# Transformer layer with routed experts: earlier issue of the last expert weights, an address read ahead, one reordered ScalarE step, and a later start of the first batch's routing

## The chip, the cores and the metric

The kernel runs on one core of one Trainium2 chip. The metric is device microseconds of one execution; a median of several executions is given. One further execution was profiled, and all rows below come from it.

## The reference

Two sequences of 2048 tokens with 256 features go through one layer: causal attention with 16 heads of 16 features, whose scores are a dot product plus a phase term, then a residual and a layer norm, then a mixture of experts, residual and norm. Cut to what matters:

```python
scores = scores_dot + lam * scores_phase
attn = softmax(where(causal, scores, -inf))
x = layernorm(x + (attn @ v) @ Wo)
gating = softmax(x @ Wg + bg)              # 8 experts, the best 2 of each token
h = silu((x @ W1[e] + b1[e]) * (x @ W3[e] + b3[e]))
y = sum over the 2 experts of gate * (h @ W2[e] + b2[e])
out = layernorm(x + y @ Wf + bf)
```

## The kernel before

The program has five stages, each with its own instruction stream on every engine; the engines meet by semaphores.

**Prepare** makes query, key and value features and stores them in DRAM.

**Attention** (`attend`, L1047) works through 8 quads of 4 heads. A quad covers one sequence in 4 chunks of 512 queries; chunk c has 4, 8, 12 or 16 key blocks, which makes 40 steps a quad and 320 in all. Each step has two score units on TensorE (L1162), an exponential of 128x1024 on ScalarE (L1221) and a sum of values on TensorE (L1181). The exponentials of a step lie in one of six places of the tile `probs`. Before a chunk's scores can start, the largest score of each of its rows must be known: TensorE computes score tiles for this (`Maxima.send`, L275), VectorE reduces them (L285, L288), joins them (L294), TensorE turns the result into a row (L300), VectorE keeps it (L307), and GpSimd places it under the queries by DMA (L315). This is done up to three chunks ahead.

**Routing** is interleaved with attention. Tokens are handled in 8 batches of 512. A batch is divided by its softmax sums, projected by `Wo` (L1583), normed, and its two experts per token are chosen; that is some 45 small VectorE instructions. GpSimd then puts its rows into a DRAM table sorted by expert (L1716, "puts", 8 of 132 KB a batch). Batches 0 to 3 belong to the first sequence and are ready while quads 4 to 7 of attention still run; batches 4 to 7 come in the last quad and after it. SyncE loads each batch (`Routing.load`), and stores its normed rows (`keep_rows`, L1526).

The order of all this is set by `Plan` (L716): it walks through the work with assumed costs and writes one list of events, which every engine follows. `route_due` (L906) says from when a batch's first step may be entered; a batch of the first sequence may start once its attention has arrived in DRAM and a spacing since the last batch is over.

**After the last attention step** the last batch's own quarter of heads is divided in place (L1563, L1565) and moved by SyncE in four small DMAs (`move_own`, L1572) to the other heads' rows; then batch 7 is projected, routed and put. SyncE, after those four DMAs, sends the last expert weights: four blocks of `w2` (1 MB each) into places 0 to 3 of `probs`, `bias1` into places 4 and 5, and `bias3` under the odd quads' queries (2 MB each, one row of DRAM spread over 128 partitions). Then `keep_rows` of batch 7, the last bias, and eight stores of zero rows behind each expert's last row ("pads", L1762, 129 KB each, at an address read from a table by L1761).

**Experts** (L1794) handle 71 tiles of 128 sorted rows. SyncE loads a tile's rows (L1866) from an address that it reads from the table `tile_in` (L1844). Before the first load it waits for the tables, the pads, the edge row and all puts, in this order.

**Finish** (L2018) picks each token's two expert rows, mixes them, turns them (L1392), copies them (ScalarE, `keep_mixed`, L2114), multiplies by `Wf` (L1400), adds the residual (VectorE, L2133), and norms: statistics (L1355 and following), a root on ScalarE (L1376), reciprocal and shift on VectorE (L1381, L1385), the normed rows on ScalarE (L2107). Each engine goes through the 8 batches in a pipeline; in one turn ScalarE norms batch i-4, weighs batch i, copies batch i-1 and takes the root of batch i-3.

Of the kernel before, what the change touches and what calls it, by code (L numbers as in the profile page):

```python
# [143 lines left out]
def at(view, i):  # L144

    if isinstance(i, int):
        return view[i]
    rest = " ".join("bcdef"[:len(view.shape) - 2])
    return view[bass.ds(i, 1)].rearrange(f"o a {rest} -> (o a) {rest}")
# [35 lines left out]
LAST_ROUTE = ROUTE[:1] + [("own_sums",)] + ROUTE[1:]  # L185
FIRST_LOADED, MOVED = 50000, 2500
LOADED, SPREAD, PUT_GAP, PUT = 10000, 125000, 700, 1300
# [588 lines left out]
class Plan:  # L776
# [129 lines left out]
    def route_due(self):  # L906
        if self.routed not in self.arrived or self.routed >= QC and self.group < len(self.groups):
            return None
        if self.at_step:
            return self.due  # L910
        return max(self.due, self.arrived[self.routed], self.started + SPREAD if self.routed < QC else 0)
# [134 lines left out]

def attend(nc, block, small, features, quads, highest, made, out_parts, inv_rows, first_weights, biases, later, routing):  # L1047

    plan = Plan().made()
    with ExitStack() as stack:  # L1050
# [50 lines left out]
        def _(sp):  # L1101
# [21 lines left out]
            for i in range(QC + 1, NCH - 1):  # L1123
                routing.load(sp, i, s_store, s_kept)
                routing.keep_rows(sp, i - 1)
            routing.load(sp, NCH - 1, s_store, s_kept)
            routing.keep_rows(sp, NCH - 2)
            routing.move_own(sp, out_t[:, (CHUNKS - 1) % 2], range(QUAD))
            sp.wait_ge(s_pv, QUADS * STEPS)
            sp.wait_ge(s_scores, QUADS * len(UNITS))  # L1130
            for to, rows in later:
                sp.dma_start(to, rows).then_inc(routing.s_last, 16)
            routing.keep_rows(sp, NCH - 1)
# [661 lines left out]
def experts(nc, block, features, attended, routed, keep, sorted_rows, expert_rows):  # L1795
# [4 lines left out]
    with ExitStack() as stack:  # L1800
# [53 lines left out]
        @block.sync  # L1854
        def _(sp):
            sp.wait_ge(routed.s_tables, 1)
            sp.wait_ge(routed.s_padded, 16 * NE)
            sp.wait_ge(routed.s_edge, 16)
            for i in range(2):
                sp.wait_ge(routed.s_put[i], routed.rows_put)  # L1860

            def load(s, p):
                if since(s, 4):
                    sp.wait_ge(s_xp, s - 3)
                    sp.wait_ge(s_dest, s - 3)
                sp.dma_start(rows[:, p], at(rows_in, entry(sp, tile_in, s, NE * REGION_TILES))).then_inc(s_x[p], 16)  # L1866
            pipelined(sp, SLOT_TILES, [(load, 2)], body=4)
# [145 lines left out]
def finish(nc, block, features, routed, mixed_rows, Wf, x1, weight, expert_rows, out):  # L2013

    with ExitStack() as stack:
# [77 lines left out]
        def _(act):  # L2093
# [16 lines left out]
            def keep_mixed(i, p):  # L2110
# [3 lines left out]
                act.copy(mixed_t[:, p], ps_m[:, :]).then_inc(s_mt, 1)  # L2114
            pipelined(act, NCH, [(normalise, 4), (weigh_first, 0), (keep_mixed, 1), (lambda i, p: norm.root(act, i, eps[:, 0:1]), 3)])

# [26 lines left out]
def program(nc, x, Wq, Wk, Wv, Wo, Wqp, Wkp, lambda_raw, W1, b1, W3, b3, W2, b2, Wg, bg, Wf, bf, out):  # L2143
# [9 lines left out]
    with ExitStack() as stack:  # L2153
# [16 lines left out]
        biases = [(to[:, :].rearrange("p e h -> p (e h)"), rows.rearrange("e h -> (e h)").partition_broadcast(P))  # L2170
                  for to, rows in ((bias2, b2), (bias1, b1), (bias3, b3))]
        attention = ExitStack()
# [8 lines left out]
                         (bias_g[:, :], bg.partition_broadcast(P))] + weight_blocks(w1, W1)  # L2181
        later = weight_blocks(w2, W2) + biases[1:]
        attended = attend(nc, block, att_small, features, quads, highest, made, out_parts, inv_rows, first_weights,
                          weight_blocks(w3, W3) + biases[:1], later, routing)
        attention.close()
        routed = route(nc, block, small, routing, len(later), bf, (tile_expert, tile_in, tile_number, bias_f), sorted_rows)
        mixed_rows = experts(nc, block, features, attended, routed,
# [27 lines left out]
```

## Time and profile before

| what | value |
|---|---|
| median of 3 runs | 1855.59 us (1855.54 to 1859.55) |
| the profiled execution's own time | 1852.48 us |
| its span, first to last instruction | 1850.7 us |
| busy share of the span: PE, VectorE, ScalarE, GpSimd | 92%, 68%, 48%, 19% |
| mean granted TensorE clock, of full speed | 0.967 |
| share of the chain that ended last: PE, ScalarE, VectorE, DMA, issue | 72%, 5%, 5%, 4%, 3% |

Busy shares are means over stages with different limits. Attention runs from about 237 to 1291 us, the experts from about 1338 to 1770, the finish to the end. In the table of 40 equal slices TensorE's busy share is 7 tenths, 1 tenth and 8 tenths in the slices from 1272 to 1411 us, and 9 nearly everywhere in attention.

### The profile page before, as it was taken

What the parts mean: (1) busy time and instruction counts of PE and PEld (TensorE: products, weight loads), DVE (VectorE), ACT (ScalarE), POOL (GpSimd) and SP (SyncE); (2) the same over time, 40 slices, a digit from 0 to 9 for tenths busy, and PEclk for the clock granted to TensorE, in tenths of its full rate; (3) what the DMA queues carried; (4) which work ended last, traced back from release to release, by engine and by line L of the source; (5) the groups of instructions that cost most, each with busy time, mean ns of one, the idle gap of its engine ahead of it and who ended that gap; (6) DMA issues with size and microseconds to landing.
All of it is one profiled execution on the core that took longest, in us unless ns stands there. A gap on an engine that the chain in (4) does not pass through costs nothing.

```text
span 1850.7 us, 28030 instructions
## 1 busy us (share of the span) xinstructions
PE 1694.5 (92%) x8956; PEld 871.3 (47%) x8957; DVE 1266.7 (68%) x3117; ACT 887.9 (48%) x1036; POOL 347.4 (19%) x484
## 2 busy tenths in 40 slices
PE   6999989999999999999999989997189999999955
PEld 3544444444444444444444444442145666666644
DVE  3589887787787877787887767864355555555545
ACT  2876665655555555556565545556111222222235
POOL 0000021121111212212221221223323111111112
PEclk9999979999999999999999989999599999999988
DMA  3465434020020122121220300523821111111153
GB/s 109 159 222 197 162 136 157 7 97 21 20 91 8 52 93 79 64 81 42 87 86 14 107 33 1 178 71 121 291 96 42 45 46 46 46 46 46 43 163 127
DMA packets 105203, 163.30 MB, mean 88 GB/s; under 512 B 11516, under 2 KB 65548, under 8 KB 104712
## 3 DMA queue, kind: packets, MB, share of 16 engines
q1 hardware_dynamic: 89560, 126.63, 20.7%
q0 software_dynamic: 15536, 35.28, 5.7%
q8 instruction: 62, 1.02, 0.2%
q14 instruction: 45, 0.37, 0.1%
HBM read 91.84 MB, written 69.27 MB: 87 GB/s over the span
## 4 chain that ended last, share of the span: by engine, by line
PE 72%; ACT 5%; DVE 5%; DMA 4%; issue 3%; SPq 1%; POOL 0%; DVEq 0%; ACTq 0%; POOLq 0%
PE att_ps_s L1162 22%; PE exp_ps_h L1891 13%; PE att_ps_o L1181 12%; PE att_ps_m L275 10%; PE exp_ps_y L1909 7%; DMA att_sums<-att_out_t 3%; ACT att_probs L1221 3%; DVE att_maxima L285 2%; PE exp_ps_t L1899 2%; PE att_ps_m L1583 1%; PE fin_ps_y L1400 1%; PE exp_ps_x L1880 1%; ACT L1221 0%; PE pre_ps_h L498 0%; PE pre_ps_q L498 0%
## 5 line engine op out<-in xcount | busy, mean ns | idle before, releaser
L1221 ACT ACTIVATE att_probs<-att_ps_s 128x1024 f32<-128x1024 f32 (+3 forms) x640 | 561.9, 895 | 448.1 <-PE att_ps_s L1162 440.7
L1162 PE MATMUL att_ps_s<-att_queries,att_keys 49*128 49x512 f32 (+3 forms) x2560 | 619.6, 555 | 29.6 <-ACT att_probs L1221 22.0
L285 DVE TENSOR_REDUCE att_maxima<-att_ps_m 128x1 f32<-128x512 f32 x768 | 486.9, 683 | 111.3 <-PE att_ps_m L275 107.8
L275 PE MATMUL att_ps_m<-att_keys,att_queries 48*128 48x512 f32 (+3 forms) x1280 | 481.4, 576 | 12.2 <-DVE att_maxima L285 4.9
L275 PEld LDWEIGHTS att_ps_m<-att_keys,att_queries 48*128 48x128 f32 x1280 | 190.3, 185 | 302.0 <-DVE att_maxima L285 149.9
L1162 PEld LDWEIGHTS att_ps_s<-att_queries,att_keys 49*128 49x128 f32 x2560 | 238.3, 189 | 146.4 <-ACT att_probs L1221 102.2
L288 DVE CUSTOM_DVE_ANT_0 att_ps_m<-att_ps_m,att_future 128x128 f32<-128x128 f32 (+3 forms) x512 | 240.9, 512 | 71.4 <-PE att_ps_m L275 70.3
L1181 PE MATMUL att_ps_o<-att_probs,att_values 128*32 128x512 f32 (+3 forms) x2560 | 270.0, 536 | 1.1 <-POOL att_probs L1299 1.1
L1891 PE MATMUL exp_ps_h<-keep_w,exp_rows_t 128*128 x568 | 258.8, 599 | 10.7 <-DVE exp_rows_t L1925 10.7
L1967 ACT ACTIVATE exp_hidden<-exp_product 128x512 f32<-128x512 f32 x71 | 44.8, 631 | 352.1 <-DVE exp_product L1950 352.1
L1299 POOL TENSOR_SCALAR_AFFINE_SELECT att_probs<-att_probs 128x512 f32<-128x512 f32 x128 | 83.2, 650 | 400.5 <-ACT att_probs L1221 400.1
L1891 PEld LDWEIGHTS exp_ps_h<-keep_w,exp_rows_t 128*128 128x128 f32 x568 | 103.3, 192 | 115.9 <-issue 115.9
L1909 PE MATMUL exp_ps_y<-keep_w,exp_hidden_t 128*128 x568 | 134.6, 380 | 1.5 <-ACT exp_hidden_t L1974 1.5
L2006 POOL DMA_INDIRECT expert_rows<-exp_result,exp_dest x71 | 68.2, 961 | 343.0 <-DVE exp_dest L1935 338.7
L1181 PEld LDWEIGHTS att_ps_o<-att_probs,att_values 128*32 128x32 f32 x2560 | 65.9, 109 | 136.8 <-issue 95.2
L315 POOL DMA_DIRECT2D att_queries<-att_max_row x64 | 33.6, 530 | 463.8 <-DVE att_max_row L307 463.5
L1944 DVE TENSOR_TENSOR exp_left<-exp_ps_h,keep_bias 128x512 f32<-128x512 f32 x71 | 49.1, 691 | 88.6 <-PE exp_ps_h L1891 88.6
L1909 PEld LDWEIGHTS exp_ps_y<-keep_w,exp_hidden_t 128*128 128x128 f32 x568 | 102.5, 190 | 13.4 <-issue 2.5
L1946 DVE TENSOR_TENSOR exp_right<-exp_ps_h,keep_bias 128x512 f32<-128x512 f32 x71 | 49.1, 692 | 69.8 <-PE exp_ps_h L1891 69.8
L1716 POOL DMA_INDIRECT sorted_rows<-route_x,route_places x64 | 62.8, 981 | 58.1 <-DVE route_places L1705 40.4
L288 DVE DVE_READ_ACCUMULATOR2_ANT att_maxima<- 128x1 f32 x512 | 72.0, 141 | 0.0
L498 PE MATMUL pre_ps_q<-pre_x_t,pre_weights 128*128 128x512 f32 x128 | 61.8, 617 | 4.5 <-DVE pre_x_t L663 3.7
(194 smaller groups left out, 1390.0 us busy)
## 6 DMA issues: line engine op xcount, KB each, us to landing
att_queries<-q_parts SPq DMA_DIRECT2D x64, 192.0 KB
att_keys<-k_parts SPq DMA_DIRECT2D x64, 192.0 KB
exp_rows<-sorted_rows SPq DMA_DIRECT2D x71, 129.0 KB, 2.3
v_rows<-pre_v_sb SPq DMA_DIRECT2D x8, 1024.0 KB, 4.6
q_parts<-pre_waves SPq DMA_DIRECT2D x16, 512.0 KB, 5.2
k_parts<-pre_waves SPq DMA_DIRECT2D x16, 512.0 KB, 6.2
att_values<-v_rows SPq DMA_DIRECT2D x32, 256.0 KB
keep_w<-in_L_ffn_W_dram SPq DMA_DIRECT2D x4, 2048.0 KB, 16.7
```

The source lines that it names most:

```text
L275: pe.matmul(bank[:, 0:width], self.queries[g % 2][half, c, r, P * q:P * q + P], self.keys[g % 2][half, k, r, 0:width], start=True, stop=Tr ...
L285: dve.tensor_reduce(to, bank[:, 0:width], AX.X, ALU.max).then_inc(self.s_mr, 1)
L288: dve.tensor_tensor_reduce(out=bank[:, 0:width], in0=bank[:, 0:width], in1=self.future[:, CH - width:CH], scale=1.0, scalar=-NO_LIMIT, op0 ...
L498: mm = pe.matmul(out[:, c], weights[:, weight, k, c * P:(c + 1) * P], x_t[:, p, k], start=(k == 0), stop=(k == DK - 1))
L1162: mm = pe.matmul(score_tile(unit, first, last)[:, e], keys[g % 2][half, k // TPC, r, P * (k % TPC):P * (k % TPC) + P].bitcast(F32), querie ...
L1181: mm = pe.matmul(ps_o[VW * h:VW * h + VW, skip:CH], values[g % 2][:, k, VW * h:VW * h + VW], probs[:, step % PROBS, DUO * r + e, skip:CH], ...
L1221: act.activation(probs[:, step % PROBS, DUO * r:DUO * r + DUO, first:last], score_tile(unit, first, last), ACT.Exp, scale=SCALE).then_inc( ...
L1299: pool.affine_select(out=own, in_=own, compare_op=ALU.is_ge, fill=0.0, base=0, pattern=[[0, QUAD], [1, P]], channel_multiplier=-1).then_in ...
L1716: pool.indirect_dma_start(out=self.sorted_rows, out_offset=bass.IndirectOffsetOnAxis(ap=self.places[:, r, tile:tile + 1], axis=0), in_=sel ...
L1891: mm = pe.matmul(ps_h[p][i][:, :], rows_t[:, p, k], of_expert(w[:, k], e), start=(k == 0), stop=(k == DK - 1))
L1909: mm = pe.matmul(ps_y[p][:, :], hidden_t[:, p, k], of_expert(w2[:, k], e), start=(k == 0), stop=(k == HK - 1))
L2006: pool.indirect_dma_start(out=expert_rows, out_offset=bass.IndirectOffsetOnAxis(ap=dest[:, p:p + 1], axis=0), in_=result[:, p], in_offset= ...
```

## The change

It has four parts. `LEAD` holds back the first step of a batch of the first sequence until the next row maxima to be computed belong to a chunk at least two ahead of the one being scored. SyncE sends `bias3` in two parts, and sends the blocks of `w2`, `bias1` and `bias3` each after the wait for the last reader of its place, those with an early last reader ahead of `move_own`. The address of the experts' first tile is read after the wait for the pads and ahead of the wait for the puts. In the finish, ScalarE takes the root ahead of the copy.

```diff
-FIRST_LOADED, MOVED = 50000, 2500
+FIRST_LOADED, MOVED, LEAD = 50000, 2500, 2
 ...
     def route_due(self):
         if self.routed not in self.arrived or self.routed >= QC and self.group < len(self.groups):
+            return None
+        if self.routed < QC and self.at_step == 0 and self.groups[self.group][0] < self.chunk_scored() + LEAD:
             return None
 ...
             routing.load(sp, NCH - 1, s_store, s_kept)
+            sp.wait_ge(s_scores, units_done((QUADS - 1) * STEPS + FIRST[QC - 1]) - len(units_of(0)))
+            sp.wait_ge(s_mr, sum(MAX_TILES[n % QC] for n in range(CHUNKS - 1)))
+            sp.dma_start(*under_queries).then_inc(routing.s_last, 16)
             routing.keep_rows(sp, NCH - 2)
+            last_of = lambda place: max(step for step in range(QUADS * STEPS) if step % PROBS == place)
+            for places, load in sorted(later, key=lambda item: max(map(last_of, item[0]))):
+                if max(map(last_of, places)) < QUADS * STEPS - 2:
+                    sp.wait_ge(s_pv, max(map(last_of, places)) + 1)
+                    sp.dma_start(*load).then_inc(routing.s_last, 16)
             routing.move_own(sp, out_t[:, (CHUNKS - 1) % 2], range(QUAD))
             sp.wait_ge(s_pv, QUADS * STEPS)
             sp.wait_ge(s_scores, QUADS * len(UNITS))
-            for to, rows in later:
-                sp.dma_start(to, rows).then_inc(routing.s_last, 16)
+            for places, load in later:
+                if max(map(last_of, places)) >= QUADS * STEPS - 2:
+                    sp.dma_start(*load).then_inc(routing.s_last, 16)
+            sp.dma_start(*over_keys).then_inc(routing.s_last, 16)
             routing.keep_rows(sp, NCH - 1)
 ...
             sp.wait_ge(routed.s_edge, 16)
+            ahead = entry(sp, tile_in, 0, NE * REGION_TILES)
             for i in range(2):
                 sp.wait_ge(routed.s_put[i], routed.rows_put)
 ...
-            pipelined(act, NCH, [(normalise, 4), (weigh_first, 0), (keep_mixed, 1), (lambda i, p: norm.root(act, i, eps[:, 0:1]), 3)])
+            pipelined(act, NCH, [(normalise, 4), (weigh_first, 0), (lambda i, p: norm.root(act, i, eps[:, 0:1]), 3), (keep_mixed, 1)])
```

`under_queries` is `bias3` of experts 0 to 5, `over_keys` that of experts 6 and 7. The last readers of places 0 to 5 of `probs` are steps 318, 319, 314, 315, 316 and 317 of the 320 (counted from 0).

**SyncE around the end of attention.** Before, from the load of batch 7 on (`keep_w_54` is `w2`, `keep_bias_55` is `bias1`, `keep_bias_52` is `bias3`, L1572 is `move_own`):

```order
L1521 DMA route_x_rows<-in_L_attn_x_dram 128x4x256
L1526 DMA x_kept<-route_x_1722 128x4x256
L1572 DMA route_a_raw<-att_out_t 16x512 x4
L1132 DMA keep_w_54<-in_L_ffn_W_dram 128x8x256 x4
L1132 DMA keep_bias_55<-in_L_ffn_b_dram 128x4096
L1132 DMA keep_bias_52<-in_L_ffn_b_dram 128x4096
L1526 DMA x_kept<-route_x_1722 128x4x256
```

Of the change:

```order
L1533 DMA route_x_rows<-in_L_attn_x_dram 128x4x256
L1131 DMA keep_bias_52<-in_L_ffn_b_dram 128x3072
L1538 DMA x_kept<-route_x_1722 128x4x256
L1137 DMA keep_w_54<-in_L_ffn_W_dram 128x8x256 x2
L1137 DMA keep_bias_55<-in_L_ffn_b_dram 128x4096
L1584 DMA route_a_raw<-att_out_t 16x512 x4
L1143 DMA keep_w_54<-in_L_ffn_W_dram 128x8x256 x2
L1144 DMA keep_bias_52<-in_L_ffn_b_dram 128x1024
L1538 DMA x_kept<-route_x_1722 128x4x256
```

Of 8.4 MB, 5.8 MB now stand ahead of `move_own`, and 2.6 MB behind it.

**TensorE at batch 3, in quad 6.** Before, the projection of batch 3 (L1583) stands while ten rows with maxima tiles of quad 6's last chunk are still to come, and the turn of that chunk's maxima (L300) stands here, behind the batch's last step, directly ahead of the chunk's first scores (the L1162 row of 128x512 at the end):

```order
L1162 MATMUL att_ps_s<-att_queries_65,att_keys_66 128x128 x4
L1181 MATMUL att_ps_o<-att_probs,att_values_67 32x256 x4
L275 MATMUL att_ps_m<-att_keys_66,att_queries_65 128x512 x2
L1181 MATMUL att_ps_o<-att_probs,att_values_67 32x128 x4
L300 MATMUL att_ps_m<-pre_ident,att_neg_max 16x128
L275 MATMUL att_ps_m<-att_keys_69,att_queries_68 128x128 x2
L275 MATMUL att_ps_m<-att_keys_69,att_queries_68 128x256 x2
L275 MATMUL att_ps_m<-att_keys_69,att_queries_68 128x384 x2
L1162 MATMUL att_ps_s<-att_queries_65,att_keys_66 128x512 x2
```

Of the change, where the same turn now stands (`att_keys_69` are the keys of the next quad, so its maxima have begun):

```order
L1174 MATMUL att_ps_s<-att_queries_65,att_keys_66 128x512 x2
L275 MATMUL att_ps_m<-att_keys_69,att_queries_68 128x128 x2
L1174 MATMUL att_ps_s<-att_queries_65,att_keys_66 128x512 x2
L300 MATMUL att_ps_m<-pre_ident,att_neg_max 16x128
L1174 MATMUL att_ps_s<-att_queries_65,att_keys_66 128x512 x2
L1595 MATMUL att_ps_m<-route_wo,route_a_raw 128x264 x8
L1193 MATMUL att_ps_o<-att_probs,att_values_67 32x512 x8
```

The turn now stands ahead of the batch's projection (L1595), and four more steps of the chunk before are scored between it and the scores that need it. Batches 0 and 1 keep their place, batch 2 moves by one step, batches 4 to 7 start up to two steps earlier in the last quad.

**ScalarE in the finish.** Before, in one turn of the steady pipeline:

```order
L2107 ACTIVATE fin_normed<-fin_res,fin_shift,fin_rstd 128x256 x4
L2100 ACTIVATE fin_mixed<-fin_picked,keep_weight 128x256 x4
L2114 COPY fin_mixed_t<-fin_ps_m 128x1024
L1376 ACTIVATE fin_rstd<-fin_moments,route_eps 128x4
L2107 ACTIVATE fin_normed<-fin_res,fin_shift,fin_rstd 128x256 x4
```

Of the change:

```order
L2121 ACTIVATE fin_normed<-fin_res,fin_shift,fin_rstd 128x256 x4
L2114 ACTIVATE fin_mixed<-fin_picked,keep_weight 128x256 x4
L1388 ACTIVATE fin_rstd<-fin_moments,route_eps 128x4
L2128 COPY fin_mixed_t<-fin_ps_m 128x1024
L2121 ACTIVATE fin_normed<-fin_res,fin_shift,fin_rstd 128x256 x4
```

The root and the copy have changed places; the table load ahead of the first root moves with it.

## Rows read from the trace of the kernel before

**Rows 1.** Busy time by stretch, quads 3 to 6: stretch, its length, engines, clock, DMA.

```profile
623.20:752.60 129.40, 126.40 (x830) 59.88 (x830) 101.20 (x276) 74.70 (x88) 30.52 (x50) 1.00 0.24 80
752.60:884.70 132.10, 128.57 (x847) 59.80 (x844) 104.18 (x285) 75.62 (x89) 30.03 (x45) 1.00 0.20 65
884.70:1014.10 129.40, 126.53 (x829) 58.64 (x830) 102.51 (x278) 75.22 (x89) 29.89 (x44) 1.00 0.21 67
1014.10:1151.80 137.70, 130.38 (x831) 60.88 (x831) 103.61 (x283) 75.31 (x89) 29.76 (x44) 0.96 0.14 48
```

**Rows 2.** Timeline of TensorE, 1090 to 1101 us: start, us, instruction, idle before.

```profile
1093.51 0.27 PE L300 MATMUL att_ps_m<-pre_ident,att_neg_max 128*16 128x128 f32 x1 [1.01 <-DVE att_neg_max L294]
...
1097.84 2.08 PE L1162 MATMUL att_ps_s<-att_queries,att_keys 49*128 49x512 f32 x4 [2.25 <-DMA att_queries<-att_max_row]
```

**Rows 3.** Busy time by stretch, the half-clock stretch in quad 6.

```profile
1095.75:1105.99 10.24, 8.15 (x24) 4.04 (x26) 2.95 (x14) 3.33 (x4) 7.71 (x10) 0.50 0.28 97
```

**Rows 4.** Chain that ended last, 1290 to 1302 us: start, us, what.

```profile
1290.85 0.70 DVE att_out_t L1245
...
1296.87 0.61 SPq L1572
...
1298.79 2.13 DMA route_a_raw<-att_out_t
```

**Rows 5.** Chain that ended last, 1315 to 1339 us.

```profile
1319.54 2.90 SPq L1762
...
1327.75 7.23 DMA sorted_rows<-route_zeros
...
1335.04 0.27 SPq L1844
...
1335.76 2.60 DMA exp_rows<-sorted_rows
```

**Rows 6.** DMA issues from 1262.3, 1283, 1311.8, 1324.6 us: count, size, us to landing.

```profile
sorted_rows<-route_x,route_places POOLq DMA_INDIRECT x3, 3.0
...
x_kept<-route_x SPq DMA_DIRECT2D x1, 512.0 KB, 2.9
...
x_kept<-route_x SPq DMA_DIRECT2D x1, 512.0 KB, 18.8
...
sorted_rows<-route_x,route_places POOLq DMA_INDIRECT x1, 9.0
```

**Rows 7.** Busy time by stretch while weights, biases, pads move (last column GB/s).

```profile
1304.00:1314.00 10.00, 2.80 (x25) 2.07 (x23) 7.51 (x38) 5.06 (x8) 0.00 (x0) 0.84 1.13 367
1314.00:1320.00 6.00, 0.00 (x0) 0.00 (x0) 5.48 (x18) 0.00 (x0) 3.31 (x4) 0.50 1.02 432
1325.00:1333.00 8.00, 0.00 (x0) 0.00 (x0) 0.00 (x0) 0.00 (x0) 0.81 (x2) 0.50 1.03 269
```

**Rows 8.** Chain that ended last, 1801 to 1819 us, one turn of the finish.

```profile
1812.39 3.72 PE fin_ps_y L1400 x16
1816.11 0.89 PE fin_ps_m L1392 x8
...
1817.02 1.02 ACT fin_mixed_t L2114
```

**Rows 9.** Timeline of ScalarE, TensorE, VectorE in the finish.

```profile
1797.18 1.01 ACT L2114 COPY fin_mixed_t<-fin_ps_m 128x1024 f32<-128x1024 f32 x1 [3.08 <-PE fin_ps_m L1392]
1798.21 1.28 ACT L1376 ACT_TABLE_LOAD   x1
...
1803.82 0.99 ACT L2114 COPY fin_mixed_t<-fin_ps_m 128x1024 f32<-128x1024 f32 x1
...
1829.62 3.72 PE L1400 MATMUL fin_ps_y<-fin_wf,fin_mixed_t 128*128 128x256 f32 x16 [1.10 <-ACT fin_mixed_t L2114]
1829.80 0.18 DVE L1381 RECIPROCAL fin_rstd<-fin_rstd 128x4 f32<-128x4 f32 x1 [2.14 <-ACT fin_rstd L1376]
...
1834.08 1.22 DVE L2133 TENSOR_TENSOR fin_res<-fin_ps_y,keep_x 128x1024 f32<-128x1024 f32 x1
```

More of the change, by code:

```diff
@@ L1044, in load, with attend @@
                      self.rows_v[row, :, :, g % NQ * QUAD * VW:(g % NQ + 1) * QUAD * VW]).then_inc(arrived, 16)
-def attend(nc, block, small, features, quads, highest, made, out_parts, inv_rows, first_weights, biases, later, routing):
+def attend(nc, block, small, features, quads, highest, made, out_parts, inv_rows, first_weights, biases, later, under_queries, over_keys, routing):
     plan = Plan().made()
@@ L1865, in load @@
                     sp.wait_ge(s_dest, s - 3)
-                sp.dma_start(rows[:, p], at(rows_in, entry(sp, tile_in, s, NE * REGION_TILES))).then_inc(s_x[p], 16)
+                first = ahead if isinstance(s, int) and s == 0 else entry(sp, tile_in, s, NE * REGION_TILES)
+                sp.dma_start(rows[:, p], at(rows_in, first)).then_inc(s_x[p], 16)
             pipelined(sp, SLOT_TILES, [(load, 2)], body=4)
@@ L2170, in program @@
         biases = [(to[:, :].rearrange("p e h -> p (e h)"), rows.rearrange("e h -> (e h)").partition_broadcast(P))
-                  for to, rows in ((bias2, b2), (bias1, b1), (bias3, b3))]
+                  for to, rows in ((bias2, b2), (bias1, b1))]
+        half_3 = lambda part: (bias3[:, part].rearrange("p e h -> p (e h)"), b3[part].rearrange("e h -> (e h)").partition_broadcast(P))
         attention = ExitStack()
@@ L2181, in program @@
                          (bias_g[:, :], bg.partition_broadcast(P))] + weight_blocks(w1, W1)
-        later = weight_blocks(w2, W2) + biases[1:]
+        later = [((k,), load) for k, load in enumerate(weight_blocks(w2, W2))] + [((HK, HK + 1), biases[1])]
+        seen = 2 * (QC - 1)
         attended = attend(nc, block, att_small, features, quads, highest, made, out_parts, inv_rows, first_weights,
-                          weight_blocks(w3, W3) + biases[:1], later, routing)
+                          weight_blocks(w3, W3) + biases[:1], later, half_3(slice(0, seen)), half_3(slice(seen, NE)), routing)
         attention.close()
-        routed = route(nc, block, small, routing, len(later), bf, (tile_expert, tile_in, tile_number, bias_f), sorted_rows)
+        routed = route(nc, block, small, routing, len(later) + 2, bf, (tile_expert, tile_in, tile_number, bias_f), sorted_rows)
         mixed_rows = experts(nc, block, features, attended, routed,
```

## The prediction

> **What bounds the kernel now.** I read the table of 40 slices first: TensorE is busy nearly all through attention and the experts, and idle between them and in the finish. So a gain in attention counts only where TensorE waits or runs at its lower clock, and between the stages only on the chain that ended last.
>
> In attention I cut the trace at the first score matmul of each quad. Quads 3, 4 and 5 take 129.4, 132.1 and 129.4 us and each holds one routing batch; quad 6, with batch 3, takes 137.7 [rows 1]. Its TensorE busy time is above quad 5's by 3.9 us and its idle time by 4.4 (7.3 against 2.9), and only there is the mean granted clock below 1. The timeline shows why: the last chunk's negated maxima are ready only at 1093.5, the row is then placed by DMA, and the first scores start at 1097.84 [rows 2]. From 1095.75 on the granted clock is 0.5 (1.2 of 2.4 GHz) for 10.24 us, 8.15 of them busy [rows 3], which costs half of that, 4.1 us. Idle 4.2 above the three quads' mean (7.3 against 3.1) and 4.1 for the clock make some 8 us.
>
> Between attention and experts I followed the chain. The last value sum ends at 1290.8; own quarter divided and sent by 1296.87 to 1298.79, landed 2.13 us later [rows 4]. Then the projection, norm, choice and places of batch 7 run without a wait for DMA until SyncE writes the pads. One pad's issue is held for 2.90 us, the others take about 0.33; the last is issued at 1327.75 and lands 7.23 later, at 1334.98, and 0.78 after that the first tile's load is issued, which lands in 2.60 [rows 5]. The same small size lands in 2.60 there and 7.23 here; rows of `x_kept` land in 2.9 us in an empty queue and in 18.8 behind the two biases [rows 6]. So the weights and biases, 8.4 MB issued from 1299.5 at 367 to 432 GB/s [rows 7], hold up the pads.
>
> In the finish the chain of a batch is 3.72 projection, 0.89 turn, 1.02 copy and 0.12 issue, 5.75 us, TensorE and ScalarE in turn [rows 8].
>
> **Attention, 8.0 us gained.** `LEAD` moves some 45 VectorE instructions of batch 3 behind the last maxima of quad 6. The turn then has four steps of scores between it and the scores that need it. What is late next is TensorE itself: its work in quads 4 to 7 is the same, only the gap and the low clock go. The moved batch still has to be fitted in, now beside the small tiles of the next quad's first chunks, whose row is turned a whole chunk ahead. Bounds: against quad 4, the slowest like quad, the gain is 5.6; against quad 5, 8.3. The clock's 4.1 and all of quad 6's idle time above quad 5's make 8.5, the upper end. Batch 2 moves by a step; its quad shows no low clock, so I cost it at nothing, and if its cover goes it costs what quad 4 shows above quad 5, 2.7 us. Batches 4 to 7 start earlier by up to two steps, into a stretch that TensorE bounds; nothing.
>
> **Between the stages, 6.0 us gained.** Ahead of the four own DMAs now stand, on SyncE: `bias3` for six experts behind batch 7's load, which lands long before the end; two blocks of `w2` and `bias1` behind waits for steps 314, 315 and 317. The waits hold `keep_rows` of batch 6 not at all (it comes first) and the four own DMAs not before 1296.87, since `bias1` may go about 1 us before the last sum, some 7 us ahead of them. What remains behind them is 2.6 MB, at 367 GB/s 7.1 us, over by about 1309, ahead of the first pad at 1316. So the pads meet an empty queue. Without the held issue (2.90 less 0.33) the last is issued at 1325.2. Landing takes 2.6 (the tile's load) to about 3 (`x_kept` empty): 1327.8 to 1328.2. The last put is issued at 1324.6 and lands after 9.0 us in the queue, puts in a calm stretch after 3.0 [rows 6]: 1327.6. Pads and puts, 2.1 MB in about 9 us, come near the 269 GB/s that such packets reached [rows 7], so I allow 1.5 us more: the wait ends at 1327.8 to 1329.7, I take 1328.5, and 6.5 us are gained.
>
> From this goes what the own DMAs lose. `bias1`, 2.1 MB, takes 4.9 us at 432 GB/s and 7.8 at 269, beside batch 6's puts; issued at about 1289.7, its data run from about 1292 to 1297 or 1300, and the own rows' data would pass at about 1299. I take 0.5 late; bounds 0 and 2.9 (one block of `w2`, 1.05 MB at 367 GB/s, still ahead of it). The address read ahead saves up to the 0.72 between 1335.04 and 1335.76 [rows 5], but only if the puts land last; the pads and the puts come out level, and I take 0. Together 6.0; bounds 2.4 (1334.98 less 1329.7, less 2.9) and 7.9 (1334.98 less 1327.8, plus 0.72). The extra DMA of the halved bias costs an issue beside other waits. The experts themselves keep their pace: nothing in them is touched.
>
> **Finish, 1.6 us gained.** The first root and its table load, 1.28 and 0.30, stand behind a copy that waits 3.08 us for TensorE [rows 9]; ahead of it they lie in that wait. ScalarE is then free one step earlier, and the copy at 1803.82 is set by TensorE's turn, which ended at about 1802.8: 0.95 us. The cycle of 5.75 is not shortened. At the end VectorE waits 2.14 us for a root behind the last copy (at 1829.80), and so starts the last residual at 1834.08, though its projection ended at 1833.34 [rows 9]: 0.7 us more. The copy can be held by a root's 0.30 where ScalarE is late; the earlier batch's statistics are ready by then, so I count nothing. Bounds 0 and 3.3: a low-clock stretch of 3.41 us costs 1.7 in this stage, and may go or not.
>
> **Sum.** 8.0 + 6.0 + 1.6 = 15.6 us. Against the profiled execution's own 1852.48 that gives 1836.9. Its time lies 3.1 below the median of the runs, 1855.59; against that, which is the measure, 1840.0.
>
> **Rivals.**
>
> *The stall only moves.* Batch 3's VectorE work, now behind the turn, makes the next quad's first maxima late. For it: the same work made one chunk late before. Against it: those tiles are small, and a whole chunk of 16 steps lies ahead. Attention gains nothing: 1848.0.
>
> *The own rows wait in the queue.* What the rows show is that 0.5 MB took 18.8 us behind two biases that were issued earlier [rows 6]. If much of the 3 MB or so of `w2` and `bias1` that may go in the last microseconds is still unsent at 1297, the own rows, and all of batch 7 with them, come 4 us later than I took, most of one bias at 432 GB/s (4.9): 1844.0. By the Trainium skill, "DMA: Bandwidth & Descriptors", section "Queues, rings and completion order", each DMA engine takes the descriptors of one issuing queue in ring order, so that small transfers issued after a bias start behind it. The trace agrees: 18.8 against 2.9 us. Against it: by the rates of rows 7 the bias is through about when the own rows come.
>
> *The small parts do nothing.* The pads land last, the finish stays bound by its cycle from the first batch on: no gain in the finish, 1841.6.
>
> *Slower.* The stall of quad 6 comes at each of the last quad's four chunks, because routing behind maxima leaves every row one chunk late: 4 x 8.0 = 32 us lost, against 15.6 gained, 1872.0. It decides where a turn stands behind the last scores of the chunk before it; in the order of the change none of the last quad's does, so this needs VectorE to run far behind.
>
> **How the numbers follow.** The forecast has 0.63, the moved stall 0.10, the queue 0.15, the small parts 0.10, slower 0.02. The bounds sum to 8.0 (5.6 + 2.4 + 0) and 19.7 (8.5 + 7.9 + 3.3), that is 1847.6 and 1835.9. The range 1835.5 to 1848.0 holds the first four cases at their middle values. A change of 0.3%, 5.6 us, is what a measurement of this kernel can tell from none. Faster by more has 0.93: the forecast, the queue, the small parts and most of the moved stall; within 0.3% 0.05, where a moved stall meets a late tail; slower 0.02.
>
> **What would show it.** Right: quad 6 takes about 129.5 us, with no clock of 0.5 in it; no pad's issue is held; pads and puts land within about 4 us of their issue; the first tile's load goes about 39 us after the last value sum, against 44.9 before; the four own DMAs land about 10 us after that sum, as before; VectorE waits for no root in the finish's last two batches. Wrong: a gap ahead of a chunk's first scores in quad 7, own rows landing 13 us or more after the last sum, or the last pad still landing 7 us after its issue.

## The result, and the profile after

The changed kernel takes 1847.35 us (median of 5 runs, 1842.27 to 1856.92), the kernel before 1857.79 beside it. The ratio is 0.9953, with a 95% interval of 0.9935 to 0.9971: 8.7 us faster (5.4 to 12.1); the two medians lie 10.4 apart. The prediction had 15.6, and 1840.0 in all. Its range, 1835.5 to 1848.0, holds the time, at the upper edge.

Cut into stages, from the first scores of the first quad to the last value sum (attention), from there to the first expert's first product (tail), to the end of the last expert product (experts) and to the end of the span (finish), the two profiled executions read, in us:

| | start | attention | tail | experts | finish | span |
|---|---|---|---|---|---|---|
| before | 237.2 | 1053.6 | 49.1 | 429.4 | 81.5 | 1850.7 |
| changed | 238.4 | 1058.6 | 42.5 | 428.7 | 79.5 | 1847.7 |

Tail and finish gave 8.6. Attention, where 8.0 were forecast to come, is 5.0 longer. Quads 3 to 7 of the changed kernel, busy time by stretch (stretch, its length, PE, PEld, DVE, ACT and POOL busy, granted clock, DMA share, GB/s):

```profile
624.00:756.00 132.00, 128.12 (x832) 60.04 (x832) 101.15 (x276) 74.87 (x88) 30.69 (x50) 0.99 0.24 78
756.00:889.00 133.00, 129.69 (x844) 59.76 (x843) 104.20 (x285) 75.69 (x89) 30.06 (x45) 0.99 0.20 65
889.00:1021.40 132.40, 128.54 (x836) 61.09 (x837) 105.28 (x286) 75.49 (x89) 29.70 (x44) 0.99 0.20 65
1021.40:1155.60 134.20, 130.22 (x835) 61.34 (x836) 104.86 (x286) 75.30 (x89) 29.71 (x44) 0.97 0.14 49
1155.60:1297.00 141.40, 131.08 (x827) 57.11 (x827) 82.95 (x252) 85.60 (x106) 37.30 (x51) 0.96 0.45 145
```

The last quad of the kernel before, in the same view:

```profile
1151.80:1290.80 139.00, 130.15 (x836) 57.92 (x836) 87.29 (x263) 85.72 (x106) 36.59 (x50) 0.99 0.38 121
```

Against [rows 1], quad 6 is 3.5 us shorter, not 8; quad 5 is 3.0 longer, quad 7 is 2.4 longer, and quad 3, whose order is the same in both, is 2.6 longer. The mean clock of quad 6 is 0.97 in place of 0.96, that of quad 7 is 0.96 in place of 0.99. The timeline of ScalarE and TensorE in quad 7 shows what happens there (start, us, instruction, idle before it):

```profile
1225.25 1.28 ACT L1388 ACT_TABLE_LOAD   x1
1225.29 0.92 PE L1174 MATMUL att_ps_s<-att_queries,att_keys 49*128 49x384 f32 x4 [0.33 <-ACT att_probs L1233]
1226.55 0.30 ACT L1388 ACTIVATE route_rstd<-route_moments,route_eps 128x4 f32<-128x4 f32 x1
1226.86 1.28 ACT L1233 ACT_TABLE_LOAD   x1
1228.15 1.73 ACT L1233 ACTIVATE att_probs<-att_ps_s 128x1024 f32<-128x1024 f32 x2
1229.23 1.55 PE L1174 MATMUL att_ps_s<-att_queries,att_keys 49*128 49x384 f32 x8 [3.03 <-ACT att_probs L1233]
```

ScalarE takes batch 4's root between two exponentials: one table load to get to the root, one to get back, 2.86 us with the root. The kernel has two score tiles. With both full and waiting for exponentials, TensorE may not write a third, there are no maxima left in the last quad, and the values need exponentials too: it idles for 3.03 us. Behind that the granted clock falls to half for 6.83 us:

```profile
1230.36:1237.19 6.83, 6.55 (x34) 2.71 (x32) 3.21 (x15) 4.47 (x10) 1.28 (x3) 0.50 0.20 71
```

In quads 5 and 6 the same stands at the same place, the end of the third chunk, where the causal mask leaves narrow tiles (384 columns and fewer in place of 512). Both gaps come behind a root's table loads (timeline of TensorE):

```profile
963.47 1.93 PE L1174 MATMUL att_ps_s<-att_queries,att_keys 49*128 49x384 f32 x8 [0.98 <-ACT att_probs L1233]
...
1095.96 1.41 PE L1174 MATMUL att_ps_s<-att_queries,att_keys 49*128 49x384 f32 x8 [0.97 <-ACT att_probs L1233]
```

Half clock follows for 3.41 us in quad 5 and 6.83 us in quad 6. In the kernel before the first scores of quad 6's last chunk waited for their row [rows 2]; that wait is gone.

The chain between attention and experts (start, us, what):

```profile
1303.13 0.60 SPq L1584
...
1305.27 3.45 DMA route_a_raw<-att_out_t
...
1332.53 2.53 DMA sorted_rows<-route_zeros
1335.12 0.28 SPq L1856
1335.89 2.11 DMA exp_rows<-sorted_rows
```

The last value sum ends at 1297.04, so the own rows (batch 7's quarter, sent by the four small DMAs) land 11.7 us behind it (10.1 before), the last pad lands in 2.53 us in place of 7.23 [rows 5], and the first tile's load goes at 38.85 in place of 44.97. No pad's issue is held: each takes 0.33 to 0.38.

In the finish, ScalarE, TensorE and VectorE (timeline, as above):

```profile
1794.33 1.28 ACT L1388 ACT_TABLE_LOAD   x1
...
1797.39 1.01 ACT L2128 COPY fin_mixed_t<-fin_ps_m 128x1024 f32<-128x1024 f32 x1 [1.47 <-PE fin_ps_m L1404]
...
1803.09 1.01 ACT L2128 COPY fin_mixed_t<-fin_ps_m 128x1024 f32<-128x1024 f32 x1 [0.93 <-PE fin_ps_m L1404]
...
1827.23 3.72 PE L1412 MATMUL fin_ps_y<-fin_wf,fin_mixed_t 128*128 128x256 f32 x16 [1.10 <-ACT fin_mixed_t L2128]
...
1829.57 0.18 DVE L1393 RECIPROCAL fin_rstd<-fin_rstd 128x4 f32<-128x4 f32 x1 [0.94 <-ACT fin_rstd L1388]
...
1830.98 1.23 DVE L2147 TENSOR_TENSOR fin_res<-fin_ps_y,keep_x 128x1024 f32<-128x1024 f32 x1 [1.04 <-PE fin_ps_y L1412]
```

The table load lies in the wait for TensorE; from copy to copy it is 5.70 us, against 6.64 in [rows 9] (1797.18 to 1803.82). The last residual starts 0.03 us behind its projection (1827.23 + 3.72), where VectorE had been late by 0.74. VectorE's wait for a root is 0.94 us there in place of 2.14.

### The profile page after: what moved, and what is told of

Its sections match the earlier page's. It is cut to its first block, busy times and chain, and to the rows that moved or that the text cites. A ratio compares the mean times of both kernels' runs of the same rounds, so it can differ in the third digit from the quotient of the medians.

```text
span 1847.7 us, 28032 instructions
## 1 busy us (share of the span) xinstructions
PE 1699.6 (92%) x8956; PEld 872.5 (47%) x8957; DVE 1266.6 (69%) x3117; ACT 888.2 (48%) x1036; POOL 347.6 (19%) x484
## 4 chain that ended last, share of the span: by engine, by line
PE 73%; ACT 5%; DVE 4%; DMA 3%; issue 2%; SPq 1%; POOL 0%; DVEq 0%; ACTq 0%; POOLq 0%
PE att_ps_s L1174 23%; PE exp_ps_h L1905 13%; PE att_ps_o L1193 13%; PE att_ps_m L275 10%; PE exp_ps_y L1923 7%; ACT att_probs L1233 3%; DMA att_sums<-att_out_t 2%; DVE att_maxima L285 2%; PE fin_ps_y L1412 2%; PE att_ps_m L1595 2%; PE exp_ps_t L1913 2%; PE exp_ps_x L1894 1%; ACT L1233 0%; ACT fin_mixed_t L2128 0%; ACT L1388 0%
## 5 line engine op out<-in xcount | busy, mean ns | idle before, releaser
L1174 PEld LDWEIGHTS att_ps_s<-att_queries,att_keys 49*128 49x128 f32 x2560 | 238.4, 190 | 142.7 <-ACT att_probs L1233 100.6
L1193 PE MATMUL att_ps_o<-att_probs,att_values 128*32 128x512 f32 (+3 forms) x2560 | 276.4, 548 | 0.1
L1958 DVE TENSOR_TENSOR exp_left<-exp_ps_h,keep_bias 128x512 f32<-128x512 f32 x71 | 49.1, 691 | 88.5 <-PE exp_ps_h L1905 88.5
L1960 DVE TENSOR_TENSOR exp_right<-exp_ps_h,keep_bias 128x512 f32<-128x512 f32 x71 | 49.1, 691 | 69.1 <-PE exp_ps_h L1905 69.1
```

Source lines behind the costliest of these rows:

```text
L1174: mm = pe.matmul(score_tile(unit, first, last)[:, e], keys[g % 2][half, k // TPC, r, P * (k % TPC):P * (k % TPC) + P].bitcast(F32), querie ...
L1193: mm = pe.matmul(ps_o[VW * h:VW * h + VW, skip:CH], values[g % 2][:, k, VW * h:VW * h + VW], probs[:, step % PROBS, DUO * r + e, skip:CH], ...
```

## The experiments

Theory A after the result: the routing rule moves the stall. What it moves is batches 2 and 3, not the first batch, as the title has it, and batches 4 to 7 follow. It takes batch 3's VectorE work off the last maxima of quad 6, but puts a root with its two table loads where TensorE has only narrow tiles to do. Theory B was the recorded one, that the rule is worth 8 us and the profile had bad luck. Each profile's quads (us), first those without the rule, then those with it, then the variants:

| kernel | 3 | 4 | 5 | 6 | 7 | attention |
|---|---|---|---|---|---|---|
| before | 129.4 | 132.1 | 129.4 | 137.7 | 139.0 | 1053.6 |
| changed, no rule | 131.0 | 132.6 | 129.6 | 140.6 | 140.9 | 1064.3 |
| before, root ahead | 132.7 | 132.3 | 129.3 | 138.1 | 140.8 | 1061.2 |
| changed | 132.0 | 133.0 | 132.4 | 134.2 | 141.4 | 1058.6 |
| changed, again | 132.1 | 133.5 | 132.4 | 132.3 | 140.8 | 1059.9 |
| before, rule alone | 132.1 | 132.6 | 134.2 | 133.9 | 141.0 | 1060.0 |
| batch 4 later | 130.2 | 133.4 | 134.2 | 133.5 | 138.9 | 1054.7 |
| rule for batch 3 | 130.4 | 131.5 | 129.5 | 130.4 | 139.8 | 1047.9 |
| lead 3 | 130.0 | 131.1 | 127.3 | 128.8 | 138.9 | 1041.7 |
| lead 3, bias behind | 131.9 | 130.3 | 127.7 | 128.8 | 140.9 | 1048.1 |
| no tables, lead 2 | 129.4 | 131.2 | 129.8 | 129.9 | 131.3 | 1037.2 |
| VectorE root, lead 2 | 130.5 | 137.3 | 131.5 | 131.5 | 131.2 | 1048.4 |
| VectorE root, no rule | 130.9 | 139.7 | 129.8 | 138.2 | 133.2 | 1057.2 |
| VectorE root, lead 3 | 131.0 | 131.1 | 127.7 | 128.8 | 133.3 | 1040.8 |

**The change without its rule.**

```diff
-        if self.routed < QC and self.at_step == 0 and self.groups[self.group][0] < self.chunk_scored() + LEAD:
-            return None
```

> All of the change but the routing rule; batch 3 is routed where it was before, ahead of the last maxima of quad 6. Theory A (the stall only moved: what the rule gains in quad 6 it gives back in quad 7, where batch 4 now stands where TensorE has only narrow tiles): tail 6.1 and finish 2.2 us remain, so about 8 us under the kernel before, 0.9957, the changed kernel's own time within 3 us; quad 6 again about 137 us with 10 us of granted clock 0.5, and quad 7 about 139. Theory B (the recorded prediction: the rule is worth 8 us, and the profiled execution of the changed kernel only had bad luck in attention): some 8 us slower than the changed kernel, at the kernel before or 2 us under it, 0.999 to 1.0.

1847.47 us, 0.9956 (0.9936 to 0.9977): the changed kernel's own time. What is left of the change lies in tail and finish, and it makes the whole gain, 8.2 us. Theory B falls.

**The rule alone**, the same two lines added to the kernel before, with `LEAD = 2`.

> The kernel before with the routing rule alone; weights, biases, address and root stand where they were. Theory A: within 3 us of the kernel before, 0.9985 to 1.0015; quad 6 shorter by 3 to 8 us, quad 7 longer by 2 to 5, with a gap of about 3 us and a stretch of clock 0.5 some 73 us into it. Theory B: 8 us faster than the kernel before, 0.9957, with quad 7 at about 139 us.

1856.25 us, 0.9991 (0.9976 to 1.0006): nothing that can be measured, though quad 6 is 4 us shorter than before:

```profile
889.70:1023.90 134.20, 130.20 (x836) 61.58 (x837) 105.04 (x286) 75.42 (x89) 29.61 (x44) 0.97 0.20 64
1023.90:1157.80 133.90, 129.91 (x836) 61.69 (x837) 105.00 (x286) 75.39 (x89) 29.63 (x44) 0.97 0.14 49
1157.80:1298.80 141.00, 130.91 (x827) 57.45 (x827) 82.80 (x252) 85.62 (x106) 37.22 (x51) 0.96 0.38 120
```

Quad 5 (first row) is 4.8 longer. Over three profiles each, the rule takes quad 6 from 138.8 to 133.5, quad 5 from 129.4 to 133.0 and quad 7 from 140.2 to 141.1; attention stands at 1059.7 without and 1059.5 with it.

**The changed kernel again**, no edit.

> The changed kernel again, as an anchor for the other three and a second profile. If the quads' lengths of the first profile are the order's own (theory A), quad 7 takes 141 us again with a gap of about 3 us some 73 us into it, and quads 3 to 5 stay at 132 to 133. If they were chance (theory B), quad 7 takes 139 and quads 3 to 5 129 to 132. Time 1847 in either case, 0.9953.

1847.99 us, 0.9948 (0.9927 to 0.9968). The gap of 3.03 us is there again at 1229.75, with half clock from 1228.85 for 6.83 us; quads 5 and 7 repeat. They belong to the order, not to one execution.

**A lead of three chunks.**

```diff
-FIRST_LOADED, MOVED, LEAD = 50000, 2500, 2
+FIRST_LOADED, MOVED, LEAD = 50000, 2500, 3
```

> The changed kernel with a lead of three chunks in place of two: batches 2 and 3 now start in the third chunk of the next quad's maxima (step 31 in place of 18), batch 4 and later ones fall back to their old places in quad 7 (step 20 in place of 18). Theory A (what costs is a root with its two table loads at the end of a chunk, where TensorE has narrow tiles alone): no gap of 3 us in quad 7, no clock of 0.5 at the end of quad 6's second chunk; 4 to 8 us under the changed kernel, 0.991 to 0.993 of the kernel before. Theory B (the place of the batch does not matter once it is behind the last maxima): as the changed kernel within 2 us.

1837.65 us, 0.9905 (0.9881 to 0.9929): 10 us under the changed kernel by the change of one number. It moves batch 1 as well, and puts batch 4 back to its old place in quad 7. Batch 2's root stands at step 26 of quad 5, not behind step 31 as expected, with a gap of 0.57 us behind it. Batch 3's root now stands at step 33 of quad 6, amid full-width scores, maxima and values (timeline):

```profile
1122.83 1.28 ACT L1388 ACT_TABLE_LOAD   x1
1124.12 0.30 ACT L1388 ACTIVATE route_rstd<-route_moments,route_eps 128x4 f32<-128x4 f32 x1
1124.43 1.28 ACT L1233 ACT_TABLE_LOAD   x1
...
1125.25 1.02 PE L1174 MATMUL att_ps_s<-att_queries,att_keys 49*128 49x512 f32 x4
...
1126.81 2.04 PE L1174 MATMUL att_ps_s<-att_queries,att_keys 49*128 49x512 f32 x8 [0.23 <-ACT att_probs L1233]
```

The same 2.86 us on ScalarE leave TensorE idle for 0.23 here, since it has values and maxima to do meanwhile. Quads 5 and 6 have no half clock left.

**No table loads in attention.**

```diff
-        self.norm.root(act, i, self.made.eps[:, 0:1])
+        act.wait_ge(self.norm.s_var, i + 1)
+        if since(i, 1):
+            act.wait_ge(self.norm.s_done, i * TPC)
+        act.activation(self.norm.rstd[:, :], self.norm.var, ACT.Identity, bias=self.made.eps[:, 0:1]).then_inc(self.norm.s_std, 1)
```

> The changed kernel, with the routing's square root replaced by a plain copy of the variance, so that ScalarE loads no table for it during attention (1.28 us for the root and 1.28 to get back to exponentials, at each of the eight batches). Left out: the root of the routing's norm; the same instructions otherwise. Theory A (the exponentials that stand behind the two table loads starve TensorE where it has only narrow tiles left, and the low clock follows): the gaps of 0.97, 0.97 and 3.03 us in quads 5, 6 and 7 and the clock of 0.5 behind them are gone; quad 5 about 129, quad 6 about 129 to 131, quad 7 about 137 to 138; attention 8 to 10 us shorter than in the changed kernel, 1837 to 1840 in all. Rival C (VectorE's own routing instructions, some 45 for a batch, starve the maxima whatever ScalarE does): the quads stay within 1 us of the changed kernel's, 1845 to 1848.

1832.71 us, 0.9883 (0.9854 to 0.9912); attention 1037.2, more than the 8 to 10 us that theory A gave. Nothing but the tables went, and every gap above 0.7 us behind exponentials went with them:

```profile
883.70:1013.50 129.80, 126.95 (x835) 60.46 (x836) 105.03 (x286) 72.62 (x87) 29.56 (x44) 1.00 0.21 66
1013.50:1143.40 129.90, 126.94 (x835) 60.58 (x836) 104.95 (x286) 72.62 (x87) 29.61 (x44) 1.00 0.15 51
1143.40:1274.70 131.30, 126.50 (x827) 55.88 (x827) 83.92 (x252) 76.07 (x99) 37.23 (x51) 1.00 0.49 156
```

VectorE's load is that of the changed kernel (105.03 against 105.28 in quad 5), so rival C falls. Quad 7, with three batches, is 10 us shorter. This kernel leaves the root out, so its output is not the layer's.

**The rule for batch 3 alone.**

```diff
-        if self.routed < QC and self.at_step == 0 and self.groups[...
+        if self.routed == QC - 1 and self.at_step == 0 and self.groups[...
```

> The changed kernel with the rule for batch 3 alone: batch 2 starts a step earlier again, as in the kernel before (root at step 18 of quad 5 in place of 20), and batch 3 two steps later than in the changed kernel (root at step 22 of quad 6); batch 4 at step 21 of quad 7, its root at 24, behind the narrow tiles. Theory A: quad 5 129.5 in place of 133, quad 7 139 in place of 141, quad 6 132 to 135; 3 to 6 us under the changed kernel, 0.992 to 0.994 of the kernel before. If batch 2's step is nothing, as the prediction had it, quad 5 stays at 132 to 134 and the time at 1846.

1840.66 us, 0.9917 (0.9892 to 0.9942), a little better than expected. With batch 2 a step earlier, quad 5 is at 129.5 again, and quad 6 at 130.4:

```profile
884.80:1014.30 129.50, 126.46 (x830) 58.76 (x831) 102.17 (x278) 75.24 (x89) 29.95 (x44) 1.00 0.20 67
1014.30:1144.70 130.40, 126.73 (x832) 59.89 (x833) 102.74 (x280) 75.14 (x89) 29.63 (x44) 0.99 0.15 50
1144.70:1284.50 139.80, 130.14 (x837) 57.24 (x837) 89.22 (x266) 85.61 (x106) 37.57 (x50) 0.99 0.43 134
```

Quad 7 missed its expectation: 139.8, with a gap of 2.41 us still behind the root of batch 4.

**Batch 4 not before step 24 of the last quad.**

```diff
+        if self.routed == QC and self.at_step == 0 and self.steps_scored() < (QUADS - 1) * STEPS + 24:
+            return None
```

> The changed kernel, where batch 4's routing may not start before step 24 of the last quad, so that its root stands behind the narrow tiles of the third chunk (root at step 25 in place of 20). Batches 2 and 3 stay as in the changed kernel. Theory A: no gap of 3 us and no low clock at 1229; quad 7 139 in place of 141.4, and about 2 us under the changed kernel, 0.994 of the kernel before, if batch 7 does not come later for it (the tail then still 42 to 44). Rival C: the wait moves with the batch and quad 7 stays at 141.

1850.47 us, 0.9975 (0.9955 to 0.9995). Quad 7 took 138.9 as expected, without the gap at 1229. But the proviso failed: the own rows landed 17.74 us after the last sum, and the first tile's load went at 45.2. SyncE's queue (timeline) and the medians from issue to landing (DMA issues from 1292 us):

```profile
1290.74 0.37 SPq L1540 DMA_DIRECT2D x_kept<-route_x  x1
1291.16 1.77 SPq L1139 DMA_DIRECT2D keep_w<-in_L_ffn_W_dram  x2
1292.97 2.57 SPq L1139 DMA_DIRECT2D keep_bias<-in_L_ffn_b_dram  x1
1298.90 2.72 SPq L1586 DMA_DIRECT2D route_a_raw<-att_out_t  x4
```

```profile
keep_bias<-in_L_ffn_b_dram SPq DMA_DIRECT2D x1, 2048.0 KB, 15.7
...
route_a_raw<-att_out_t SPq DMA_DIRECT2D x4, 32.0 KB, 8.7
```

Batch 6's `keep_rows` stands on SyncE ahead of the early weights. Routed later, it held them, and 4 MB went in the 8 us before the own rows, which took 8.7 us to land. This is the recorded rival of the own rows in the queue. The Trainium skill, "DMA: Bandwidth & Descriptors", section "Queues, rings and completion order", has each DMA engine take one queue's descriptors in ring order; the trace agrees: a median of 8.7 us here, and of 3.5 in the changed kernel, where the same 4 MB had been issued 7 to 16 us ahead.

**Lead of three, and the second bias behind the own rows.**

```diff
-                if max(map(last_of, places)) < QUADS * STEPS - 2:
+                if max(map(last_of, places)) < QUADS * STEPS - 3:
...
-                if max(map(last_of, places)) >= QUADS * STEPS - 2:
+                if max(map(last_of, places)) >= QUADS * STEPS - 3:
```

> The changed kernel with a lead of three chunks, and the second bias sent behind batch 7's own rows in place of ahead of them. If the own rows' late landing (11.7 us after the last value sum in the changed kernel, 10.1 before) comes of that bias in the queue, they land 10 us after the sum or earlier, and the tail is 1 to 2 us shorter, 41 us; 4.7 MB then go behind the own rows, at 367 GB/s some 13 us, over before the first pad, so that no pad is held. 1835 to 1837 in all. If the late landing is the queue's small cost whatever is sent, the tail stays at 42 to 44, and the time at that of the lead of three alone, 1837.7.

1838.44 us, 0.9902 (0.9880 to 0.9925): no difference to the lead of three that can be measured. In the profile the own rows land 10.8 us after the sum (11.9 with the bias ahead) and the load goes at 38.1 in place of 39.5. The bias costs about a microsecond, the low end of what was expected, too little for the runs to tell.

**The kernel before with the finish's root ahead of the copy.**

> The kernel before with the finish's root ahead of the copy of the turned tile, and nothing else of the change. By the recorded prediction 1.6 us faster: the last score's projection to the end of the span some 79.9 in place of 81.5 us, the first copy that follows a root 5.75 us behind the one before it, and VectorE's last residual straight behind its projection. If the root only moves the wait, the finish stays at 81 to 81.5. Attention and tail as in the kernel before, within 4 us by chance.

1853.55 us, 0.9979 (0.9963 to 0.9994), 3.9 us; the finish takes 77.9 in place of 81.5. The 3.41 us at half clock that the kernel before shows at 1805.7, and the kernel with the rule alone at 1811.3, are in none of the profiles with this order.

**The root on VectorE**, with the rule as changed (`LEAD = 2`), without it, and with a lead of three. ScalarE's event is dropped, and ahead of `shift`:

```diff
+        self.step(dve, dve.tensor_scalar(v, norm.var, LN_EPS, None, ALU.add))
+        self.step(dve, dve.tensor_scalar(y.bitcast(I32), v.bitcast(I32), -0.5, float(0x5F3759DF), ALU.mult, ALU.add))
+        for _ in range(2):
+            self.step(dve, dve.tensor_tensor(t, y, y, ALU.mult))
+            self.step(dve, dve.scalar_tensor_tensor(t, t, -0.5, v, ALU.mult, ALU.mult))
+            self.step(dve, dve.scalar_tensor_tensor(y, t, 1.5, y, ALU.add, ALU.mult))
```

> The changed kernel itself (lead of two chunks) with the root on VectorE. Theory A: no gap above 0.5 us at the end of the third chunks, no low clock behind them, quads 5, 6 and 7 at 130, 130 and 132; 1830 to 1835, 0.988. Rival C: as the changed kernel, 1847.

1841.01 us, 0.9915 (0.9891 to 0.9939): between the theories. Quads 5 to 7 came within 1.5 us of what theory A had, but quad 4, with batch 1, took 137.3 us, with half clock for 6.83 us from 771.5 and for 3.41 from 836.3. Ahead of the first stretch VectorE's maxima are late (timeline of TensorE):

```profile
770.24 1.09 PE L275 MATMUL att_ps_m<-att_keys,att_queries 48*128 48x512 f32 x2 [1.21 <-DVE att_maxima L285]
```

The root's new instructions did not make that gap: it comes 16 us into the quad, and batch 1's first VectorE instruction 67 us into it. The kernel before has a gap of 0.88 us there, the change without its rule one of 1.34, neither with half clock behind it. Only the second stretch falls where the new instructions run. What lengthened quad 4 stays open; the order is also one that was planned for a root on ScalarE.

> The changed kernel without the routing rule, and with the root on VectorE: what is the rule worth once no table is loaded? If the stall of quad 6 is VectorE's, as the prediction read it (batch 3's instructions ahead of the last maxima), it is still there: first scores of the last chunk 4 us late, 10 us of low clock, quad 6 at 136 to 138 and the other quads at 129 to 132; the rule would then be worth 6 to 8 us, 1838 to 1842 here. If the table loads made that stall too, quad 6 takes 130 and the time is that of the root on VectorE with a lead of two within 2 us.

1846.43 us, 0.9936 (0.9913 to 0.9959). Quad 6 stalls as in the kernel before, without any table load near (timeline of TensorE):

```profile
1102.48 0.27 PE L300 MATMUL att_ps_m<-pre_ident,att_neg_max 128*16 128x128 f32 x1 [0.96 <-DVE att_neg_max L294]
...
1106.81 2.08 PE L1172 MATMUL att_ps_s<-att_queries,att_keys 49*128 49x512 f32 x4 [1.80 <-DMA att_queries<-att_max_row]
```

So that stall is VectorE's, as predicted. Where no table is loaded the rule is worth 5.4 us (1846.43 less 1841.01); quad 6 goes from 138.2 to 131.5 and quad 5 from 129.8 to 131.5. The time itself missed the 1838 to 1842 expected, and quad 4, expected at 129 to 132, took 139.7. There a wait for maxima does stand straight behind batch 1's root on VectorE, with half clock for 10.24 us from 840.2 (timeline of TensorE):

```profile
838.71 0.33 PE L275 MATMUL att_ps_m<-att_keys,att_queries 48*128 48x128 f32 x1 [1.10 <-DVE att_maxima L285]
```

So the eight instructions, which stand in place of one, are not always free.

> The changed kernel with a lead of three chunks, and the routing's root taken off ScalarE: VectorE works out the reciprocal root itself (a first guess from the bits of the variance and two steps of Newton, 8 small instructions of about 0.22 us in place of one), so that no table is loaded in attention and nothing is left out of the result. Theory A (the table loads are what costs): attention 1037 to 1042 us as without tables, tail 1 to 2 us shorter, 1828 to 1833 in all, 0.985 to 0.988 of the kernel before. Rival C (VectorE's instructions are what costs): the 1.5 us more for each batch show up in the quads, attention at 1045 to 1055, 1838 to 1845.

1829.38 us, 0.9849 (0.9821 to 0.9878): the fastest, 28 us under the kernel before and 18 under the changed one, nothing left out. Attention took 1040.8, as theory A had it; the tail did not get shorter, as the first tile's load goes 39.7 us after the last sum. Its last quad:

```profile
1144.50:1277.80 133.30, 128.59 (x840) 57.30 (x836) 91.94 (x286) 76.14 (x96) 44.12 (x58) 1.00 0.49 156
```

## Why the prediction was right and wrong

**Attention: the step that failed.** The prediction said that with the gap and the low clock gone from quad 6 "What is late next is TensorE itself". What is late next is ScalarE. I had followed the moved batch's 45 VectorE instructions and not its root, which holds the exponentials for 2.86 us. The mechanism in quad 6 was right: with the tables gone the stall stays without the rule and goes with it. Of its 8.0 us, 5.3 came (138.8 to 133.5), since the root now starves TensorE there as well. Two costs put at nothing were not. Batch 2's step, with its bound of 2.7, cost 3.6 in quad 5, which was back at 129.5 where that step was taken back. The earlier start of batch 4 went, by the prediction, "into a stretch that TensorE bounds; nothing"; it cost 2.4 in quad 7 in the first pair of profiles and 0.9 on the mean of three. Net: nothing. The rival of the moved stall gave 1848.0, close to the time, but blamed VectorE and the next quad's first maxima; the place is the end of the same chunk and the engine ScalarE, so its nearness is luck.

The missing rows were in the trace before. Quad 7 was no stretch that TensorE bounds: it was idle there for 8.85 us (139.0 less 130.15), and nearly all of that was waiting for exponentials (waits of TensorE from 1151.8 to 1290.8: total us, times, longest):

```profile
PE att_ps_s L1162 <- ACT att_probs L1221: 7.9, 14, 1.8
```

Batch 5's root is part of that. Its two table loads stand on the chain that ended last (start, us, what), and one of the two longest waits comes behind them (timeline of TensorE):

```profile
1249.64 1.28 ACT L1376
1251.25 1.28 ACT L1221
```

```profile
1253.62 2.04 PE L1162 MATMUL att_ps_s<-att_queries,att_keys 49*128 49x512 f32 x8 [1.82 <-ACT att_probs L1221]
```

The Trainium skill, "ScalarE: Activation LUTs", section "Table sets: the hidden batching unit", puts exponential and square root in different sets, and prices each switch at about 2.7 us. The two loads are in the trace; here each took 1.28 us, and the measurement decides.

The quads were also measured against one execution. The kernel before was profiled with attention at 1053.6; two more profiles of its order in attention gave 1064.3 and 1061.2. Quad 3, whose order is the same in all three, took 129.4, 131.0 and 132.7.

**Between the stages: 6.0 predicted, 6.1 in the two profiles.** Over three profiles without the early weights and four with them (the changed kernel twice, the change without its rule, lead of three) the load goes at 44.5 and 39.35 us after the last sum, 5.1 less. No pad was held and the pads landed in 2.53, as forecast. The own rows' loss was taken as 0.5 and was 0.6 to 2.6, inside its bound of 2.9, and past it where batch 4 and those behind it came later (5.5 with the rule for batch 3 alone, 7.6 with batch 4 held to step 24).

**Finish: 1.6 predicted, 3.6 in the profile of that edit alone.** The two waits went as read, 0.94 and 0.7. Most of the rest is the half-clock stretch: the turn it falls into takes 7.43 us from copy to copy, and 5.7 without it. These 1.7 were named in the bound and left out of the sum. The changed kernel's own profile shows only 2.0, as its second copy comes 8.65 us behind the first (7.41 in the kernel before); its second profile has 7.29 there and gains 3.8.

**The sum.** Measured apart, the rule is worth 0 (1.7, within its interval of -1.1 to 4.5), the rest 8.2 together; predicted 8.0 and 7.6. That the time lies in the range says little for the sum: its largest term came to nothing, and the range reached just to the case in which attention gains nothing (1848.0).

## What to carry to other kernels

When a step is moved, list what it issues on every engine, and ask of each engine what stands behind it at the new place: here the 2.86 us of a root with its table loads cost TensorE 0.2 us among full-width tiles with maxima still to do (quad 6, lead of three), 1.0 among narrow tiles with maxima (quads 5 and 6 of the changed kernel), 1.2 and 1.8 among full-width tiles without maxima (batches 6 and 5 in its quad 7), and 3.0 among narrow tiles without them. A stall read off one quad of one execution should be priced against several executions, since like quads of the same order differed by more than 3 us. If a stage needs a rare function only for a few numbers, VectorE may work it out without tables: 8 instructions in place of one, about 1.6 us.

## What the runs showed of the hardware

Short gaps were followed by half clock, which cost about as much again or more, if a stretch costs half its length: in quad 5 of the changed kernel, 0.98 us of idle TensorE and then 3.41 us at 0.5, in quad 7 3.03 us and then 6.83. Not every gap was: in the last quad of the kernel before, a wait of 1.82 us at 1253.62 had none behind it, and one of 1.82 at 1275.50 had 3.41 us. Taking the tables of seven roots out of attention, 14 loads or 18 us of ScalarE's time, shortened it by 21 us (1058.6 to 1037.2), though ScalarE was busy for little more than half of it (75 of 132 us in quad 5). Four rows of 32 KB landed in a median of 3.5 us or of 8.7, by how short a time before them 4 MB had been issued.
